# Sums of the score products on GpSimd, a second home for one tile's turned rows, and a last tile in halves

## The chip, the cores and the metric

The kernel runs on one core of one Trainium2 chip. The metric is the time of one execution on the device in microseconds, the median of three runs. PE, DVE, ACT, POOL and SP are the queues of TensorE, VectorE, ScalarE, GpSimd and SyncE; each takes its instructions in the order written, and they meet at semaphores.

## What is computed

Eight batches of 256 rows by 1024 features pass through a gated block: autocorrelation attention, then a dense layer with 16 low-rank experts, each added through tanh of a gate.

```python
corr = ifft(fft(q) * conj(fft(k))).real      # q = layernorm(x), k = v = ctx, by feature column, over 256 positions
w, idx = top_k(corr, 11); w = softmax(w)
out = sum_i w[i] * v[min(idx[i] + pos, 255)]
x = x + tanh(g_xattn) * out
h = layernorm(x)
x = x + tanh(g_ffn) * (h @ W.T + b + sum_e probs[e] * (h @ A[e].T) @ B[e].T)
```

## The kernel before, in words

The transforms over the 256 positions are matmuls with cosine and sine tables, on sums and differences of mirrored rows. The attention part is cut into 16 units (a batch's 512 feature columns each), the dense part into 16 tiles of 128 rows by 1024 features. Every step is a small helper function on its engine, and each engine's helpers are called in an order written out by hand, so the order of the calls is the schedule. A unit's way, with the engine and the line of each helper's instructions:

- Values: fold_values (POOL, L1279 to L1285), round_values (ACT, L563), rest_of_values (POOL, L1289), even_values and odd_values (PE, L275 to L284 and L294 to L296), copied from PSUM into V by copy_even_values and copy_odd_values (ACT, L571, L577).
- Queries: row_sums, row_squares and normalize_queries (ACT), query_scales (POOL, L1243 to L1248), fold_queries (POOL, L1270, L1271), query_spectra (PE, L266).
- Scores: score_products (DVE, L917, L918), **score_sums** (DVE, L922, L923), scores (PE, L307), copy_scores (ACT, L583), unfold_scores (DVE, L928, L930).
- Weights: first_tops and last_tops (DVE), top_softmax and all_exps (ACT), choose (DVE, L958), fold_weights (POOL, L1306), turn_weights (PE, L316), copy_weights (ACT, L615).
- Products and result: even_weights (PE, L321, L322), even_products (DVE, L967, L968), odd_weights (PE, L326, L327), odd_products (DVE, L975, L976), constant_term (ACT, L620), product_sums (POOL, L1312, L1313, over 1024 columns each; DVE for units 0, 14 and 15), outputs (PE, L333, L334), add_outputs (DVE, L991 to L994).

A tile's way: output_sums, output_squares (ACT), row_scales (POOL), normalize_rows (ACT, L639) into xhat, turn_rows (PE, L341), round_rows (ACT, L646, xT_hi) and rest_of_rows (DVE, L1016, xT_lo), ffn_rounded (PE, L354, 32 matmuls) and ffn_rest (PE, L361, 16 matmuls), gated_bias (POOL, L1295), add_ffn (DVE, L1023), store (SP, L177), which also loads the rows of the batch three further on. The two halves of xT, and xhat, have one buffer each; round_rows(j) waits until ffn_rest(j - 1) is through with xT:

```python
act.wait_ge(ft_full, j + 1)
if j > 0:
    act.wait_ge(f_full, j)
```

prepare_weights(0) to (15) builds the dense weight once, a half of a 128-row block each time: PE multiplies the experts (L255), DVE adds W (L908), ACT rounds (L498), POOL takes the rest (L1300). The buffers of A are xhat and gbias, so the bias row is loaded (after_weights on SP) only when PE has done the last of them; the first normalize_rows scales it. PE starts with 13 products of zeros while the first loads come in.

From unit 4 on, PE repeats one round for each k: even_weights(k), turn_rows(k - 3), even_values(k + 2), odd_weights(k), query_spectra(k + 2), ffn_rounded(k - 3), odd_values(k + 2), scores(k + 2), outputs(k), turn_weights(k + 1), ffn_rest(k - 3). DVE and POOL have loops of their own (L1161, L1374) with the same stagger, and ACT's order is written out.

Of the kernel before, what the change touches and what calls it, by code (L numbers as in the profile page):

```python
# [11 lines left out]
P = 128  # L12
# [32 lines left out]
def build(nc, x, xq, ctx_kv, v_last, g_attn, g_ffn, W, bias, A, B, probs, table, value_table, inverse, out):  # L45
    with ExitStack() as ctx:
# [33 lines left out]
        V = sb("V", [P, 2, 4, HALF])  # L80
# [11 lines left out]
        xT_hi, xT_lo = xT[:, 0, :, :], xT[:, 1, :, :]  # L92
# [34 lines left out]
        first_step = sem("first_step")  # L127
        vl2_done, kv_fold, kv_hi, kv_lo = (sem(n) for n in ("vl2_done", "kv_fold", "kv_hi", "kv_lo"))
# [16 lines left out]
        def x_tile(b, r):  # L145
            return xr[:, b % RING, r, :]

# [7 lines left out]
        def _(sp):  # L155
# [18 lines left out]
            def store(j):  # L174
                b, r = j // 2, j % 2
                sp.wait_ge(f_evac, j + 1)
# [31 lines left out]
            load_queries(3)  # L208
            after_weights(2)
            load_values(3)  # L210
            load_queries(4)
            store(0)
            load_values(4)
            store(1)
            store(2)
            load_queries(5)
            load_values(5)
            store(3)
            store(4)
            load_values(6)  # L220
            load_queries(6)
            store(5)
            store(6)
            load_values(7)
            load_queries(7)
            for k in range(7, 15):
                store(k)
            store(15)
            for b in range(BATCH):
                for r in range(2):  # L230
                    sp.wait_ge(st_out[b][r], 16)

        @block.tensor
        def _(pe):
# [110 lines left out]
            def ffn_rounded(j):  # L345
# [5 lines left out]
                for k in range(KD):  # L351
                    for wt in (w_hi, w_lo):
                        for q in range(2):
                            mm(fo_ps[:, q, :], xT_hi[:, k, :], wt[:, k, q * HALF:(q + 1) * HALF],  # L354
                               start=(k == 0 and wt is w_hi), stop=False)

            def ffn_rest(j):
                pe.wait_ge(ft_lo, j + 1)
                for q in range(2):
                    for k in range(KD):  # L360
                        last = mm(fo_ps[:, q, :], xT_lo[:, k, :], w_hi[:, k, q * HALF:(q + 1) * HALF],  # L361
                                  start=False, stop=(k == KD - 1))
                last.then_inc(f_full, 1)

            query_spectra(0)
            even_values(0)
# [4 lines left out]
            prepare_weights(2)  # L371
            query_spectra(1, corr_done, 2)
            even_values(1, vo_evac, 1)
            prepare_weights(3)
            scores(1, qp_done, 4)
            odd_values(1, ve_evac, 2)
            prepare_weights(4)
            turn_weights(0)
            prepare_weights(5)
            even_weights(0, wf_done, 1)  # L380
            prepare_weights(6)
            odd_weights(0, p2e_done, 2)
            even_values(2, vo_evac, 2)
            query_spectra(2, corr_done, 4)
            prepare_weights(7)
            outputs(0, ve_evac, 3)
            turn_weights(1, p2o_done, 2)
            prepare_weights(8)
            even_weights(1, wf_done, 2)
            odd_values(2, x1_step, 3)  # L390
            scores(2, qp_done, 6)
            odd_weights(1, p2e_done, 4)
            prepare_weights(9)
            prepare_weights(10)
            query_spectra(3, corr_done, 6)
            prepare_weights(11)
            outputs(1, vo_evac, 3)
            prepare_weights(12)
            even_values(3, x1_step, 6)
            prepare_weights(13)  # L400
            turn_weights(2, p2o_done, 4)
            odd_values(3, ve_evac, 4)
            even_weights(2, wf_done, 3)
            scores(3, qp_done, 8)
            odd_weights(2, p2e_done, 6)
            query_spectra(4, corr_done, 8)
            even_values(4, vo_evac, 4)
            odd_values(4, ve_evac, 5)
            prepare_weights(14)
            prepare_weights(15)  # L410
            outputs(2, vo_evac, 5)
            scores(4, qp_done, 10)
            turn_rows(0, corr_done, 10)
# [1072 lines left out]
```

## Time and profile before

| | us |
|---|---|
| median of 3 runs | 510.67 (509.52 to 511.95) |
| the profiled execution | 512.31 |
| its span, first to last instruction | 510.5 |
| PE busy in the span | 480.0 (94%) |
| DVE busy | 406.1 (80%) |
| POOL busy | 324.7 (64%) |
| ACT busy | 293.4 (57%) |
| mean granted clock of PE | 0.983 |

The span is what the timeline shows; the execution's time has 1.8 us around it. Busy shares are means over stages: the windows view gives them by stretch. In a timeline, the columns are the start, the duration, the engine, the line and the operation, and in brackets the idle time of the engine before it and what ended it. A granted clock of 1.00 is 2.4 GHz, 0.50 is 1.2 GHz.

### The profile page before, as it was taken

How to read it: one execution, taken by the hardware profiler on the slowest of the kernel's cores; microseconds unless marked ns; L12 is line 12 of the kernel's file. 1: busy time of each engine (PE TensorE's matmuls, PEld its weight loads, DVE VectorE, ACT ScalarE, POOL GpSimd, SP SyncE). 2: the span in 40 equal slices, each digit the busy share in tenths (PEclk: the TensorE clock that was granted, in tenths of full speed). 3: DMA queues.
4: the chain of work that ended last, by engine and by line, in shares of the span. 5: the costliest groups of instructions: out<-in, count | busy, mean ns of one | idle time of the engine just before them, and what ended most of it. 6: DMA issues, size and time to landing. Idle time of an engine off the chain costs nothing.

```text
span 510.5 us, 5956 instructions
## 1 busy us (share of the span) xinstructions
PE 480.0 (94%) x1914; PEld 322.2 (63%) x1914; DVE 406.1 (80%) x705; ACT 293.4 (57%) x592; POOL 324.7 (64%) x244
## 2 busy tenths in 40 slices
PE   8787999884999999999999999999999999999996
PEld 3345454543576767667667767676767667766774
DVE  1599999897689989897989898989898888658210
ACT  4458866577835756595759394939766615520200
POOL 0315879798569794968787879696969751410400
PEclk9898999998799999999999999999999999999999
DMA  7993203107000432024302070206101101011111
GB/s 252 408 379 124 82 0 125 43 40 247 1 0 20 146 121 86 0 83 156 134 1 84 21 268 1 82 2 247 42 31 53 53 31 42 0 42 42 42 41 42
DMA packets 11087, 46.13 MB, mean 90 GB/s; under 512 B 1712, under 2 KB 1712, under 8 KB 9136
## 3 DMA queue, kind: packets, MB, share of 16 engines
q1 hardware_dynamic: 10496, 45.75, 24.0%
q8 instruction: 15, 0.25, 0.2%
q14 instruction: 16, 0.13, 0.1%
q10 hardware_dynamic: 560, 0.00, 0.1%
HBM read 37.36 MB, written 8.39 MB: 90 GB/s over the span
## 4 chain that ended last, share of the span: by engine, by line
PE 76%; POOL 7%; DVE 6%; ACT 5%; DMA 3%; issue 3%; SPq 0%; ACTq 0%; DVEq 0%; POOLq 0%
PE fo_ps L354 22%; PE fo_ps L361 10%; PE vo_ps L333 5%; PE vo_ps L334 5%; PE tq_ps L266 5%; PE tq_ps L307 4%; PE xw_ps L316 3%; PE xw_ps L321 3%; PE xw_ps L326 2%; PE xw_ps L327 2%; PE xw_ps L322 2%; PE tq_ps L341 2%; PE fo_ps L255 2%; DMA pairs<-in_g_ffn 1%; POOL KV_r L1289 1%
## 5 line engine op out<-in xcount | busy, mean ns | idle before, releaser
L354 PE MATMUL fo_ps<-w_hi,xT_r 128*128 128x512 f32 x256 | 85.2, 414 | 2.2 <-ACT xT_r L646 2.2
L354 PE MATMUL fo_ps<-w_lo_r,xT_r 128*128 128x512 f32 x256 | 80.4, 395 | 0.0
L361 PE MATMUL fo_ps<-w_hi,xT_r 128*128 128x512 f32 x256 | 64.3, 403 | 0.0
L354 PEld LDWEIGHTS fo_ps<-w_hi,xT_r 128*128 128x128 f32 x256 | 47.9, 188 | 18.9 <-issue 5.3
L1312 POOL TENSOR_TENSOR WX<-WX 128x1024 f32<-128x1024 f32 x13 | 31.3, 2408 | 41.7 <-DVE WX L976 41.7
L354 PEld LDWEIGHTS fo_ps<-w_lo_r,xT_r 128*128 128x128 f32 x256 | 48.1, 188 | 11.7
L361 PEld LDWEIGHTS fo_ps<-w_hi,xT_r 128*128 128x128 f32 x256 | 47.3, 188 | 11.9 <-issue 1.4
L1306 POOL TENSOR_TENSOR prob<-left 128x512 f32<-128x512 f32 x32 | 40.1, 1273 | 16.7 <-DVE left L958 16.7
L1295 POOL TENSOR_TENSOR xr<-xr,gbias 128x1024 f32<-128x1024 f32 x16 | 38.1, 2382 | 18.5 <-ACT xhat L639 18.5
L1289 POOL TENSOR_TENSOR KV_r<-KV,KV_r 128x1024 fp32r<-128x1024 f32 x15 | 35.7, 2380 | 18.6 <-ACT KV_r L563 18.6
L1023 DVE TENSOR_TENSOR xr<-xr,fo_ps 128x1024 f32<-128x1024 f32 x16 | 19.4, 1215 | 33.3 <-PE fo_ps L361 33.3
L615 ACT ACTIVATE WX<-xw_ps,pairs 128x1024 f32<-128x1024 f32 x16 | 17.8, 1115 | 43.4 <-PE xw_ps L316 43.4
L646 ACT ACTIVATE xT_r<-tq_ps 128x1024 fp32r<-128x1024 f32 x16 | 16.4, 1023 | 37.9 <-PE tq_ps L341 26.1
L1313 POOL TENSOR_TENSOR WX<-WX 128x1024 f32<-128x1024 f32 x13 | 35.8, 2752 | 0.0
L307 PEld LDWEIGHTS tq_ps<-inv,QX 128*128 128x128 f32 x256 | 31.5, 195 | 5.2 <-DVE QX L923 3.2
L333 PE MATMUL vo_ps<-WX,inv 128*128 128x512 f32 x64 | 33.0, 597 | 1.5 <-DVE WX L983 0.8
L307 PE MATMUL tq_ps<-inv,QX 128*128 128x128 f32 x256 | 32.1, 280 | 2.0 <-DVE QX L923 1.9
L923 DVE TENSOR_TENSOR QX<-QX 128x512 f32<-128x512 f32 x16 | 33.0, 2064 | 0.0
L334 PE MATMUL vo_ps<-WX,inv 128*128 128x512 f32 x64 | 32.7, 592 | 0.0
L967 DVE TENSOR_TENSOR WX<-xw_ps,V 128x1024 f32<-128x1024 f32 x16 | 19.6, 1224 | 15.9 <-issue 13.0
L577 ACT ACTIVATE V<-vo_ps 128x1024 f32<-128x1024 f32 x16 | 16.2, 1015 | 25.2 <-PE vo_ps L296 25.2
L571 ACT ACTIVATE V<-vo_ps 128x1024 f32<-128x1024 f32 x16 | 16.3, 1021 | 22.2 <-PE vo_ps L284 22.0
(134 smaller groups left out, 1192.7 us busy)
## 6 DMA issues: line engine op xcount, KB each, us to landing
vt<-in_ctx SPq DMA_DIRECT2D x8, 1024.0 KB, 6.7
xr<-in_x SPq DMA_DIRECT2D x16, 512.0 KB, 3.5
out<-xr SPq DMA_DIRECT2D x16, 512.0 KB, 2.8
xq_sb<-in_xq SPq DMA_DIRECT2D x7, 1024.0 KB, 5.7
vl<-in_v_last SPq DMA_DIRECT2D x8, 512.0 KB, 4.5
w_lo<-in_W SPq DMA_DIRECT2D x8, 512.0 KB, 13.7
xq_sb<-in_xq SPq DMA_DIRECT2D x2, 512.0 KB, 6.2
xr<-in_B SPq DMA_DIRECT2D x1, 1024.0 KB, 13.0
```

The costliest lines, as they stand in the source:

```text
L266: mm(tq_ps[:, n, :], tab[:, c:c + P], src[:, :], start=True, stop=True).then_inc(q_full, 1)
L307: last = mm(tq_ps[:, n, cols], QX[:, plane, cols], inv[:, c:c + P], start=True, stop=True)
L333: mm(vo_ps[:, n, :], inv[:, c0:c0 + P], WX[:, p0, :], start=True, stop=False)
L334: last = mm(vo_ps[:, n, :], inv[:, c1:c1 + P], WX[:, p1, :], start=False, stop=True)
L354: mm(fo_ps[:, q, :], xT_hi[:, k, :], wt[:, k, q * HALF:(q + 1) * HALF], start=(k == 0 and wt is w_hi), stop=False)
L361: last = mm(fo_ps[:, q, :], xT_lo[:, k, :], w_hi[:, k, q * HALF:(q + 1) * HALF], start=False, stop=(k == KD - 1))
L923: tt(QX[:, 2, :], QX[:, 2, :], QX[:, 3, :], ALU.subtract).then_inc(qs_done, 1)
L1289: ptt(KV_r[:, 0::2, :], KV[:, 0::2, :], KV_r[:, 1::2, :].bitcast(F32), ALU.subtract).then_inc(kv_lo, 1)
L1295: ptt(x_tile(j // 2, j % 2), x_tile(j // 2, j % 2), gbias[:, :], ALU.add).then_inc(gb_added, 1)
L1306: ptt(prob[:, :, f * P:(f + 1) * P], left[:, :, 0:P], left[:, :, P:L], op).then_inc(fold_step, 1)
L1312: ptt(WX[:, 0:4:2, :], WX[:, 0:4:2, :], WX[:, 1:4:2, :], ALU.add).then_inc(p2s_done, 1)
L1313: ptt(WX[:, 4:8:2, :], WX[:, 4:8:2, :], WX[:, 5:8:2, :], ALU.subtract).then_inc(p2s_done, 1)
```

## The change

Four things change. Score_sums of units 1 to 14 moves from DVE to POOL, as the same two instructions. V gets a float32r name for the same memory, and tile 14's turned rows go into the half of V that units of even number use, so that round_rows(14) doesn't wait for f_full, and round_rows(15) waits for one tile less. The last tile's add and store are made in two halves. And the order of the helpers is written anew on all five queues. The parts of the diff that the text speaks of:

```diff
-        V = sb("V", [P, 2, 4, HALF])
+        V, V_r = whole_and_split("V", [P, 2, 4, HALF])
...
+        xT_last = V_r[:, 0, :, :].rearrange("p c n -> p (c n)").rearrange("p (s k n) -> p s k n", s=2, n=P)
...
+        def turned(j):
+            return (xT_last if j == 2 * BATCH - 2 else xT)[:, 0, :, :]
...
             def store(j):
                 b, r = j // 2, j % 2
+                if j == 2 * BATCH - 1:
+                    sp.wait_ge(half_added, 1)
+                    sp.dma_start(out[b, r][:, 0:HALF], x_tile(b, r)[:, 0:HALF]).then_inc(half_out, 16)
+                    sp.wait_ge(f_evac, j + 1)
+                    sp.dma_start(out[b, r][:, HALF:D], x_tile(b, r)[:, HALF:D]).then_inc(st_out[b][r], 16)
+                    return
...
             load_queries(3)
+            load_values(3)
             after_weights(2)
-            load_values(3)
-            load_queries(4)
-            store(0)
...
+            for k in range(0, 8):
                 store(k)
+                if k % 2 == 0:
+                    load_queries((k + 8) // 2)
+                    load_values((k + 8) // 2)
```

In ffn_rest of PE, the last matmul of tile 15's first half adds `half_full`. PE's order from prepare_weights(12), new:

```diff
+            even_weights(2, wf_done, 3)
             prepare_weights(12)
+            odd_weights(2, p2e_done, 6)
+            scores(3, qp_done, 8)
+            even_values(4, vo_evac, 4)
             prepare_weights(13)
...
             odd_values(4, ve_evac, 5)
             prepare_weights(14)
+            outputs(2, vo_evac, 5)
+            query_spectra(4, corr_done, 8)
             prepare_weights(15)
...
             turn_weights(3, p2o_done, 6)
             even_weights(3, wf_done, 4)
+            scores(4, qp_done, 10)
+            odd_weights(3, p2e_done, 8)
+            turn_rows(0, corr_done, 10)
             even_values(5, x1_step, 9)
+            odd_values(5, ve_evac, 6)
             query_spectra(5, ft_lo, 1)
...
-            for k in range(4, 11):
+            for k in range(5, 12):
                 even_weights(k, wf_done, k + 1)
                 turn_rows(k - 3, corr_done, 2 * (k + 2))
                 even_values(k + 2, x1_step, 3 * k)
                 odd_weights(k, p2e_done, 2 * (k + 1))
                 query_spectra(k + 2, ft_lo, k - 2)
+                odd_values(k + 2, ve_evac, k + 3)
                 ffn_rounded(k - 3)
-                odd_values(k + 2, ve_evac, k + 3)
                 scores(k + 2, qp_done, 2 * (k + 3))
                 outputs(k, vo_evac, k + 3)
                 turn_weights(k + 1, p2o_done, 2 * (k + 1))
                 ffn_rest(k - 3)
...
             turn_weights(13, p2o_done, 26)
+            ffn_rest(9)
             turn_rows(10, corr_done, 30)
             even_weights(13, wf_done, 14)
...
+            turn_rows(11, corr_done, 32)
             even_weights(14, wf_done, 15)
             ffn_rest(10)
...
             turn_weights(15, p2o_done, 30)
             turn_rows(12, ft_lo, 12)
+            ffn_rest(11)
             even_weights(15, wf_done, 16)
```

Behind `even_weights(15)` PE's order is unchanged: turn_rows(13), ffn_rest(12), outputs(15), ffn_rounded(13), ffn_rest(13), turn_rows(14), ffn_rounded(14), ffn_rest(14), turn_rows(15), ffn_rounded(15), ffn_rest(15). Earlier, prepare_weights 3, 4, 6, 7 and 8 each come a few steps sooner on PE, and odd_weights(0) has prepare_weights(8) ahead of it and prepare_weights(9) behind it. ACT's normalize_rows(0) still stands ahead of copy_scores(4).

```diff
             def round_rows(j):
                 act.wait_ge(ft_full, j + 1)
-                if j > 0:
+                if j == 2 * BATCH - 1:
+                    act.wait_ge(f_full, j - 1)
+                elif 0 < j < 2 * BATCH - 2:
                     act.wait_ge(f_full, j)
...
             def add_ffn(j):
...
+                if j == 2 * BATCH - 1:
+
+                    dve.wait_ge(half_full, 1)
+                    tt(rows[:, 0:HALF], rows[:, 0:HALF], fo_ps[:, 0, :], ALU.add).then_inc(half_added, 1)
+                    dve.wait_ge(f_full, j + 1)
+                    tt(rows[:, HALF:D], rows[:, HALF:D], fo_ps[:, 1, :], ALU.add).then_inc(f_evac, 1)
+                    return
```

The loops of DVE and of POOL:

```diff
-            for k in range(7, 12):
+            for k in range(7, 14):
                 first_tops(k)
                 add_outputs(k - 2)
                 even_products(k - 1)
                 rest_of_rows(k - 4)
                 add_ffn(k - 5)
-                last_tops(k)
                 odd_products(k - 1)
                 score_products(k + 1)
-                score_sums(k + 1)
+                last_tops(k)
                 choose(k)
                 unfold_scores(k + 1)
...
+            def score_sums(u):
+                pool.wait_ge(qp_done, P1_STEPS * (u + 1))
+                ptt(QX[:, 0, :], QX[:, 0, :], QX[:, 1, :], ALU.add).then_inc(qs_done, 1)
+                ptt(QX[:, 2, :], QX[:, 2, :], QX[:, 3, :], ALU.subtract).then_inc(qs_done, 1)
...
-            for k in range(8, 14):
+            for k in range(8, 12):
                 rest_of_values(k)
+                gated_bias(k - 6)
                 fold_queries(k)
-                gated_bias(k - 5)
+                if k % 2 == 1:
+                    query_scales((k + 1) // 2)
                 product_sums(k - 2)
+                score_sums(k)
+                fold_weights(k - 1)
+                fold_values(k + 1)
```

Units 12 to 15 follow the same pattern on POOL, written out; score_sums(15) stays on DVE.

## Rows read from the trace of the kernel before

**Rows 1.** Windows view of two 25 us stretches: busy us (instructions) of PE, PEld, DVE, ACT, POOL, clock

```profile
100.00:125.00 25.00, 17.95 (x69) 10.23 (x67) 21.08 (x42) 18.25 (x40) 22.75 (x18) 0.99 0.47 165
200.00:225.00 25.00, 25.00 (x109) 17.54 (x108) 22.49 (x49) 15.97 (x32) 17.05 (x15) 1.00 0.06 22
```

**Rows 2.** Timeline of PE, one unit's round: start us, us, engine line operation

```profile
266.36 1.02 PE L321 MATMUL xw_ps<-WX,tab 128*128 128x512 f32 x2
270.80 1.07 PE L326 MATMUL xw_ps<-WX,tab 128*128 128x512 f32 x2
283.13 1.95 PE L307 MATMUL tq_ps<-inv,QX 128*128 128x128 f32 x16
292.95 0.59 PE L321 MATMUL xw_ps<-WX,tab 128*128 128x512 f32 x1
```

**Rows 3.** Timeline of PE, ahead of the steady rounds; in brackets idle time before

```profile
41.53 2.85 PE L307 MATMUL tq_ps<-inv,QX 128*128 128x128 f32 x16 [1.94 <-DVE QX L923]
...
84.62 1.12 PE L333 MATMUL vo_ps<-WX,inv 128*128 128x512 f32 x2 [0.65 <-POOL WX L1313]
126.59 1.94 PE L341 MATMUL tq_ps<-tab,xhat 128*128 128x128 f32 x8 [6.56 <-DVE corr L930]
150.83 1.02 PE L333 MATMUL vo_ps<-WX,inv 128*128 128x512 f32 x2
```

**Rows 4.** Windows view of two stretches of 1 us, columns as in rows 1

```profile
44.00:45.00 1.00, 1.00 (x4) 0.84 (x4) 0.62 (x1) 0.86 (x3) 1.00 (x2) 0.50 0.00 0
126.00:127.00 1.00, 0.41 (x2) 0.44 (x3) 0.96 (x3) 1.00 (x3) 1.00 (x2) 0.50 0.00 0
```

**Rows 5.** Timelines of SP's queue and of ACT: the bias row

```profile
115.69 0.43 SPq L186 DMA_DIRECT2D gbias<-in_b  x1
...
121.72 1.15 ACT L625 ACTIVATE gbias<-gbias,pairs 128x1024 f32<-128x1024 f32 x1 [2.58 <-DMA gbias<-in_b]
```

**Rows 6.** Timelines at the end: PE, then DVE and SP's queue

```profile
447.68 1.13 PE L321 MATMUL xw_ps<-WX,tab 128*128 128x512 f32 x2 [0.33 <-ACT WX L615]
480.79 0.73 PE L354 MATMUL fo_ps<-w_hi,xT_r 128*128 128x512 f32 x2 [1.11 <-ACT xT_r L646]
...
505.81 1.22 DVE L1023 TENSOR_TENSOR xr<-xr,fo_ps 128x1024 f32<-128x1024 f32 x1 [10.36 <-PE fo_ps L361]
507.06 0.33 SPq L177 DMA_DIRECT2D out<-xr  x1
```

**Rows 7.** Timeline of DVE, the round of rows 2

```profile
271.74 1.21 DVE L1023 TENSOR_TENSOR xr<-xr,fo_ps 128x1024 f32<-128x1024 f32 x1
274.60 1.21 DVE L975 TENSOR_TENSOR WX<-xw_ps,V 128x1024 f32<-128x1024 f32 x1
276.86 1.22 DVE L917 TENSOR_TENSOR QX<-tq_ps,V 128x1024 f32<-128x1024 f32 x1
279.24 0.83 DVE L922 TENSOR_TENSOR QX<-QX 128x512 f32<-128x512 f32 x1
279.99 2.90 DVE L923 TENSOR_TENSOR QX<-QX 128x512 f32<-128x512 f32 x1
282.81 1.21 DVE L958 SCALAR_TENSOR_TENSOR left<-left,prob 128x1024 f32<-128x1024 f32 x1
```

**Rows 8.** Timeline of POOL, the round of rows 2

```profile
277.11 2.41 POOL L1312 TENSOR_TENSOR WX<-WX 128x1024 f32<-128x1024 f32 x1 [3.54 <-DVE WX L976]
279.47 2.86 POOL L1313 TENSOR_TENSOR WX<-WX 128x1024 f32<-128x1024 f32 x1
```

**Rows 9.** Page, costliest groups: GpSimd sums over 128x512

```profile
L1306 POOL TENSOR_TENSOR prob<-left 128x512 f32<-128x512 f32 x32 | 40.1, 1273 | 16.7 <-DVE left L958 16.7
```

**Rows 10.** Timelines of DVE and POOL, waits in two other rounds

```profile
170.40 2.42 DVE L922 TENSOR_TENSOR QX<-QX 128x512 f32<-128x512 f32 x1
...
172.22 2.86 POOL L1313 TENSOR_TENSOR WX<-WX 128x1024 f32<-128x1024 f32 x1
...
411.54 2.54 DVE L958 SCALAR_TENSOR_TENSOR left<-left,prob 128x1024 f32<-128x1024 f32 x1
```

More of the change, by code:

```diff
@@ L423, in _ @@
             turn_weights(4, p2o_done, 8)
+            turn_rows(1, corr_done, 12)
+            even_weights(4, wf_done, 5)
             ffn_rest(0)
-            for k in range(4, 11):
+            odd_weights(4, p2e_done, 10)
+            even_values(6, x1_step, 12)
+            query_spectra(6, ft_lo, 2)
+            odd_values(6, ve_evac, 7)
+            ffn_rounded(1)
+            scores(6, qp_done, 14)
+            turn_weights(5, p2o_done, 10)
+            outputs(4, vo_evac, 7)
+            ffn_rest(1)
+            for k in range(5, 12):
                 even_weights(k, wf_done, k + 1)
@@ L436, in _ @@
                 ffn_rest(k - 3)
-            even_weights(11, wf_done, 12)
-            turn_rows(8, corr_done, 26)
-            even_values(13, x1_step, 33)
-            odd_weights(11, p2e_done, 24)
-            query_spectra(13, ft_lo, 9)
-            odd_values(13, ve_evac, 14)
-            ffn_rounded(8)
-            scores(13, qp_done, 28)
-            outputs(11, vo_evac, 14)
-            turn_weights(12, p2o_done, 24)
-            ffn_rest(8)
             even_weights(12, wf_done, 13)
@@ L687, in _ @@
+            double_last(1)
+            prepare_weights(4)
+            copy_scores(1)
+            copy_odd_values(1)
+            row_squares(1)
+            copy_weights(0)
+            prepare_weights(5)
+            round_values(2)
+            prepare_weights(6)
+            top_softmax(1)
+            normalize_queries(2)
+            all_exps(1)
             constant_term(0)
+            copy_even_values(2)
+            prepare_weights(7)
             normalize_queries(3)
-            all_exps(1)
@@ L718, in _ @@
+            all_exps(2)
+            double_last(2)
+            prepare_weights(10)
+            copy_even_values(3)
+            copy_weights(2)
+            copy_odd_values(3)
+            output_sums(0)
+            round_values(4)
+            prepare_weights(11)
+            normalize_queries(4)
+            copy_scores(3)
+            prepare_weights(12)
+            constant_term(2)
+            copy_even_values(4)
+            normalize_queries(5)
             copy_odd_values(4)
-            prepare_weights(11)
@@ L1139, in _ @@
             first_tops(5)
+            even_products(4)
             add_outputs(3)
[L1141 removed]
             rest_of_rows(1)
+            odd_products(4)
             add_ffn(0)
[L1144 removed]
             score_products(6)
[L1146 removed]
             last_tops(5)
```

475 lines of the change are left out of this document (213 added, 262 removed).

## The prediction

> **What bounds the kernel now.** I read the windows view first: from 150 us to 350 us every stretch looks like the second of [rows 1], PE busy for all of its 25 us at full clock, while DVE has 22.5 and POOL 17.1. PE's own timeline shows the same as a pattern: even_weights (L321) comes back after 292.95 - 266.36 = 26.59 us [rows 2], with no gap between. The change takes no matmul away, so a round can't get shorter than 26.59 us; it can only get longer, if an operand comes late. Then I read PE's timeline of the rest. Ahead of the rounds PE waits: 17.95 of 25 us busy between 100 and 125, with POOL at 22.75 [rows 1]. Its largest wait is 6.56 us before turn_rows(0), and outputs(3), where the packed stretch begins, starts at 150.83 [rows 3]. Behind two of the gaps the granted clock is at the lower level, 1.2 GHz: near 44 us, after PE waited 1.94 us at 41.53 [rows 3], and near 126 [rows 4]. The 6.56 us come from ACT's order: copy_scores(4) is queued behind normalize_rows(0), and that behind the bias row, which SP issues at 115.69 and which is used at 121.72 [rows 5]. At the end PE waits 1.11 us for each of the last two tiles' rounding (480.79 is one), and after its last matmul come one add of 1.22 us and a store, issued at 507.06 [rows 6], that ends the span of 510.5.
>
> **The steady rounds (k = 5 to 12).** All times here are from the start of even_weights(k), 266.36 in [rows 2]. The new PE order of a round holds the same work and puts odd_values ahead of ffn_rounded, so scores(k+2) is due where it was: 283.13 - 266.36 = 16.8 [rows 2]. Odd_weights still ends at 270.80 + 1.7 = 6.2 to 6.4.
> DVE: add_ffn runs from 271.74 for 1.21, so it is done at 6.5. Before, last_tops stood next (272.95 to 274.60, 1.65 us), now odd_products does: start 6.5 instead of 8.2. It takes 276.86 - 274.60 = 2.26, score_products 279.24 - 276.86 = 2.38 [rows 7]; they end at 11.1. Last_tops is done at 12.8, and choose (L958) is next.
> POOL: product_sums(k) starts 277.11 - 274.60 = 2.5 after odd_products, at 9.0. The first instruction takes 279.47 - 277.11 = 2.36, the second as much if nothing disturbs it [rows 7, 8]: done at 13.8. Score_sums(k+2) is queued behind it: two instructions of the size of fold_weights, 1.27 us each [rows 9], so 16.3. Against 16.8 that leaves 0.4 us: by this alone nothing is lost.
> But choose asks at 12.8, in the middle of product_sums. Its two inputs are both in SBUF, and such DVE instructions don't run beside POOL's: L922 asked at 170.40 and took 2.42, until L1313 began at 172.22 and 0.6 beyond; choose itself once took 2.54 instead of 1.21 [rows 10, 7]. And when POOL's instruction ends, it is the waiting DVE that goes first, though POOL has its next ready: L1313 takes 2.86 instead of 2.4 in each of these rounds, longer by what L922 still had to run [rows 8, 10]. So choose runs from 13.8 to about 14.9 and score_sums ends at 17.4; scores starts at 17.5, 0.7 late. The chain closes on itself (PE's odd_weights, DVE, POOL, scores, then outputs, turn_weights, ffn_rest and the next even_weights), so nothing gives it back: 8 rounds (scores 7 to 14) by 0.7 are **+5.6 us**. Bounds: 0 (score_sums gets in first) and 1.2 per round, +9.6, if choose's whole 1.21 counts and the 0.4 isn't there. I take the middle value, as L922's rows show just this. The Trainium skill (SBUF — State Buffer, "SBUF: two separate sides") says that the one of the two engines that starts first holds the shared ports for its whole instruction; who starts first when both wait it leaves open, and only the rows decide.
> On DVE score_sums cost 0.83 + 2.90, mostly waiting [rows 7]; that is removed from an engine that is not the bound, worth nothing in a packed round. The Trainium skill (GPSIMD Engine Reference, "Engine selection") would leave two-input adds on VectorE, GpSimd being about twice slower; here DVE's pair takes 3.7 us and POOL's 2.5. By the page's ratio against DVE's undisturbed time the move would cost over a microsecond on this path, more than the 0.4 us that is free.
>
> **Ahead of the rounds.** Up to outputs(3) both orders hold the same PE work. I walked the new orders of all four engines by the durations of the rows. New stations: outputs(1) at 84.6 (before 84.62), outputs(2) at 111.9, prepare_weights(15) ends at 118.8, turn_weights(3) at 120.6, turn_rows(0) at 130.2, ffn_rounded(0) at 137.3 (with odd_values(5) done), outputs(3) at 146.6 against 150.83 [rows 3]: -4.2. A step of the walk as an example: scores(3) ends at 105.2, and from there to turn_weights(3) one thing follows another: copy and unfold 2.2 us, the tops, softmax and exponentials 8.6, choose 2 (it waits for POOL), fold_weights 2.5; PE has seven groups (13.6 us) queued in the meantime and then waits 1.8. The 6.56 us split up: four groups of PE work now stand between the last prepare_weights and turn_rows(0). SP's queue works against it: load_values(3) is moved ahead of the bias load and waits for POOL's fold_values(5) (about 116), and prepare_weights(15) is later, so the bias lands near 125.5 instead of 121.7 [rows 5]. Stores 0 to 7 are now each followed on SP by loads that wait for later steps; they are due a round later, so I cost that at nothing, the cover being that round. POOL gets 2.5 us more for each unit where it was busy 22.75 of 25 [rows 1, 9]. The walk leaves PE gaps of about 2.7 us before odd_weights(0), 2.4 before outputs(1) and 2.7 before even_values(3), each longer than the 1.94 us after which the clock had fallen [rows 3, 4]. Before, windows of 1 us show half rate from 42 to 46 (44 is one of them) and from 125 to 134 (126 is one) [rows 4]; PE does half as much in them, so it lost 2 and 4 us. I count one fall more than the walk has, +1.9. Sum **-2.3 us**; bounds: -8 (the 6.56 and the clock behind it all gone), and +4 (three such falls, each a loss of 2, and 2 for POOL).
>
> **The end.** The second home for tile 14 lets round_rows(14) and (15) skip a wait for f_full that is over anyway: PE issues turn_rows(14) only behind ffn_rest(13), as before. So the two 1.11 us stay; 0, where -2.2 would be the most. Ffn_rest now stands between turn_weights and even_weights of units 13 and 15, covering a wait like the 0.33 at 447.68 [rows 6] (about 0.5 with the pipeline), and unit 14 gets one: -0.5. The last add is halved, the first half lying under PE's last eight matmuls: 1.22 to about 0.7, -0.5. The last store moves half the bytes; 510.5 - 507.06 = 3.4 bounds it between 0 and -1.7, I take -0.6, since most of a small store is not its bytes. Sum **-1.6 us**.
>
> **Sum.** 5.6 - 2.3 - 1.6 = +1.7. The profiled execution took 512.31 (span 510.5, 1.8 around it), so it would be 514.0; it lay 1.64 above the median of the three runs, 510.67, so the median comes to **512.4**. About 0.5% (2.6 us) is what a measurement of this kernel can tell from no change: 508.1 to 513.2 is "same".
>
> **Rivals.**
> A (forecast, 0.50): as above, own range 509 to 515.5.
> B, faster (0.32): choose doesn't delay score_sums, since it comes outside product_sums or loses the turn. For it: only 0.4 us decide, and exp_done could come late; against it: L1313's 2.86 in every round. Without the 5.6: 506.8.
> C, clearly slower (0.18): A's wait, and in the stage up to 90 us PE falls to 1.2 GHz behind each of the three gaps instead of one. It decides once those gaps are over 2 us; for it: the fall after 1.94; against it: a walk that errs by 0.7 us closes one of them, and shorter gaps, as the 0.65 us at 84.62 [rows 3], had no fall behind them. Two more falls by 1.9: 512.4 + 3.8 = 516.2.
> That the second home does nothing is in all three; if it did save both waits, each time were 2.2 lower.
>
> **How the numbers follow.** Faster by over 0.5%: 0.75 of B, 0.1 of A, 0.29. Slower: 0.35 of A, most of C, 0.33. Same: the rest, 0.38. The range takes B's lower part (a head at -5) and C's centre: 504.5 to 517.
>
> **What would show it.** A: in PE's timeline scores of units 7 to 14 idle about 0.7 us behind POOL's score sums, even_weights every 27.3 us, POOL's first score sum over 2 us long, choose about 2 us. B: 26.6 us rounds and full windows. Head: outputs(3) near 148.5; the clock in the windows from 40 to 100. End: both 1.11 us waits still there, 3.9 us instead of 4.7 from the last matmul to the end. Wrong altogether, if rounds stay 26.6 and outputs(3) comes after 151.

## The result and the profile after

The changed kernel takes **516.7 us** (median of 4 runs, 516.14 to 517.42) against 510.1 for the kernel before (4 runs): ratio **1.0127, 95% interval 1.0091 to 1.0163**. It is slower by 6.6 us; the forecast was 512.4, in a range that ends at 517.0, so the measured median lies only 0.3 us inside it. The profiled execution took 516.14, its span is 514.0.

TensorE's timeline at the start of a round, and GpSimd's and VectorE's ahead of it (start, duration, engine, line; in brackets the idle time before and what ended it):

```profile
267.72 1.02 PE L331 MATMUL xw_ps<-WX,tab 128*128 128x512 f32 x2
...
285.06 2.05 PE L317 MATMUL tq_ps<-inv,QX 128*128 128x128 f32 x16 [0.40 <-POOL QX L1309]
...
295.00 1.02 PE L331 MATMUL xw_ps<-WX,tab 128*128 128x512 f32 x2
```

```profile
276.75 2.41 POOL L1303 TENSOR_TENSOR WX<-WX 128x1024 f32<-128x1024 f32 x1 [3.19 <-DVE WX L990]
279.13 2.40 POOL L1304 TENSOR_TENSOR WX<-WX 128x1024 f32<-128x1024 f32 x1
281.49 2.28 POOL L1308 TENSOR_TENSOR QX<-QX 128x512 f32<-128x512 f32 x1
283.73 1.28 POOL L1309 TENSOR_TENSOR QX<-QX 128x512 f32<-128x512 f32 x1
```

```profile
277.63 1.21 DVE L932 TENSOR_TENSOR QX<-tq_ps,V 128x1024 f32<-128x1024 f32 x1
...
280.62 2.00 DVE L972 SCALAR_TENSOR_TENSOR left<-left,prob 128x1024 f32<-128x1024 f32 x1
```

Scores of unit k + 2 is the matmul group of L317, and the two sums are L1308 and L1309. The round is 27.28 us long where it was 26.59 [rows 2]. Choose (L972) asks at 280.62, in the middle of the second weight sum (L1304, which ends at 281.53), and takes 2.00 us; the first score sum (L1308), queued behind, takes 2.28 where its twin L1309 takes 1.28. In the rounds of 226.62 and 336.05 choose asks about 1.1 us later and the second sum is the long one (2.30 and 2.28). Scores waits 0.39 to 0.69 us for the sums in all 8 rounds. The bracket shows less than the round loses (0.40 of 0.69 here): the idle time counts from the modelled end of the matmul before, and when nothing is missing the next matmul starts ahead of that end.

Ahead of the rounds, the waits view of TensorE from 15 to 152 us:

```profile
PE xw_ps L326 <- POOL prob L1297: 6.0, 3, 2.9
PE xw_ps L336 <- DVE WX L982: 4.0, 3, 2.5
PE xw_ps L331 <- ACT WX L627: 3.7, 3, 1.3
PE vo_ps L285 <- DVE xr L1008: 2.7, 1, 2.7
PE vo_ps L304 <- ACT V L583: 2.4, 2, 1.2
PE vo_ps L285 <- DVE KV_r L1077: 2.4, 1, 2.4
PE vo_ps L343 <- POOL WX L1304: 2.3, 1, 2.3
PE tq_ps L351 <- DVE corr L944: 0.2, 1, 0.2
```

The columns behind the names are the sum, how often, and the longest. The single wait of 6.56 us [rows 3] is down to 0.2, but 23.7 us of others stand there. Outputs(3) starts at 150.39, only 0.44 earlier than in [rows 3].

Behind one of the longest waits the granted clock is at the lower level for about 3.5 us, behind another it isn't. TensorE's timeline and windows (length, busy, instructions, granted clock, DMA share, GB/s):

```profile
53.88 2.02 PE L336 MATMUL xw_ps<-WX,tab 128*128 128x512 f32 x2 [2.52 <-DVE WX L982]
...
65.71 1.09 PE L326 MATMUL xw_ps<-tab,prob 128*128 128x128 f32 x8 [2.86 <-POOL prob L1297]
```

```profile
54.00:55.00 1.00, 1.00 (x2) 0.50 0.00 0
...
66.00:67.00 1.00, 1.00 (x9) 1.00 0.89 377
```

The other stretch at the lower level is from 125 to 129, behind waits of 1.99 and 1.20 us; behind those of 2.27 (at 85.81) and 2.73 us (at 92.23) the clock stays at 1.00.

The end:

```profile
486.10 0.73 PE L364 MATMUL fo_ps<-w_hi,V_r 128*128 128x512 f32 x2 [1.11 <-ACT V_r L660]
```

```profile
508.97 0.69 DVE L1039 TENSOR_TENSOR xr<-xr,fo_ps 128x512 f32<-128x512 f32 x1 [8.50 <-PE fo_ps L371]
510.77 0.69 DVE L1041 TENSOR_TENSOR xr<-xr,fo_ps 128x512 f32<-128x512 f32 x1 [1.11 <-PE fo_ps L371]
```

The wait of 1.11 us stands as in [rows 6], although the rounding now writes V_r, the second home; a second one stands at 499.26. The last add ends at 511.46 and the span at 514.0, 2.5 us behind it, against 510.5 - 507.03 = 3.5 before [rows 6]. From the end of the last matmul it is 3.3 us, where the forecast had 3.9.

### The profile page after: what moved, and what is told of

Same layout as the page of the kernel before. It is cut to its first block, busy times and chain, and to the rows that moved or that the text cites. A ratio compares the mean times of both kernels' runs of the same rounds, so it can differ in the third digit from the quotient of the medians.

```text
span 514.0 us, 5957 instructions
## 1 busy us (share of the span) xinstructions
PE 478.1 (93%) x1914; PEld 318.7 (62%) x1914; DVE 373.8 (73%) x678; ACT 293.0 (57%) x592; POOL 357.9 (70%) x272
## 4 chain that ended last, share of the span: by engine, by line
PE 66%; POOL 15%; DVE 6%; issue 5%; DMA 4%; ACT 2%; SPq 1%; DVEq 0%; POOLq 0%; ACTq 0%
PE fo_ps L364 12%; PE fo_ps L371 11%; PE vo_ps L343 5%; PE vo_ps L344 5%; PE tq_ps L317 5%; POOL WX L1303 4%; POOL WX L1304 4%; PE tq_ps L276 4%; PE fo_ps L265 3%; PE xw_ps L326 3%; POOL QX L1309 3%; PE xw_ps L336 3%; PE xw_ps L331 2%; PE xw_ps L337 2%; DMA prob<-in_value_table 2%
## 5 line engine op out<-in xcount | busy, mean ns | idle before, releaser
L364 PE MATMUL fo_ps<-w_hi,xT_r 128*128 128x512 f32 x240 | 77.2, 403 | 1.1 <-ACT xT_r L660 1.1
L364 PE MATMUL fo_ps<-w_lo_r,xT_r 128*128 128x512 f32 x240 | 75.4, 395 | 0.0
L371 PE MATMUL fo_ps<-w_hi,xT_r 128*128 128x512 f32 x240 | 60.5, 404 | 0.0
L364 PEld LDWEIGHTS fo_ps<-w_hi,xT_r 128*128 128x128 f32 x240 | 44.9, 188 | 14.2 <-issue 1.9
L364 PEld LDWEIGHTS fo_ps<-w_lo_r,xT_r 128*128 128x128 f32 x240 | 45.1, 188 | 11.0
L371 PEld LDWEIGHTS fo_ps<-w_hi,xT_r 128*128 128x128 f32 x240 | 44.3, 188 | 11.2 <-issue 1.4
L1303 POOL TENSOR_TENSOR WX<-WX 128x1024 f32<-128x1024 f32 x13 | 31.3, 2404 | 26.9 <-DVE WX L990 26.5
L1297 POOL TENSOR_TENSOR prob<-left 128x512 f32<-128x512 f32 x32 | 41.9, 1328 | 8.1 <-DVE left L972 8.1
L942 DVE TENSOR_TENSOR corr<-corr,tq_ps 128x512 f32<-128x512 f32 x16 | 11.0, 685 | 47.1 <-ACT corr L595 47.1
L595 ACT ACTIVATE corr<-tq_ps 128x512 f32<-128x512 f32 x16 | 9.5, 596 | 53.9 <-PE tq_ps L317 53.9
L317 PEld LDWEIGHTS tq_ps<-inv,QX 128*128 128x128 f32 x256 | 30.6, 192 | 10.1 <-POOL QX L1309 7.8
L317 PE MATMUL tq_ps<-inv,QX 128*128 128x128 f32 x256 | 32.2, 279 | 3.6 <-POOL QX L1309 3.6
L972 DVE SCALAR_TENSOR_TENSOR left<-left,prob 128x1024 f32<-128x1024 f32 x16 | 29.3, 1834 | 6.7 <-ACT prob L620 6.5
L1044 DVE TENSOR_TENSOR xr<-xr,fo_ps 128x1024 f32<-128x1024 f32 x15 | 18.2, 1212 | 20.0 <-PE fo_ps L371 19.8
L1304 POOL TENSOR_TENSOR WX<-WX 128x1024 f32<-128x1024 f32 x13 | 31.7, 2439 | 0.0
```

Source lines behind the costliest of these rows:

```text
L317: last = mm(tq_ps[:, n, cols], QX[:, plane, cols], inv[:, c:c + P], start=True, stop=True)
L364: mm(fo_ps[:, q, :], turned(j)[:, k, :], wt[:, k, q * HALF:(q + 1) * HALF], start=(k == 0 and wt is w_hi), stop=False)
L371: last = mm(fo_ps[:, q, :], turned_rest(j)[:, k, :], w_hi[:, k, q * HALF:(q + 1) * HALF], start=False, stop=(k == KD - 1))
L972: stt(out=left[:, :, :], in0=left[:, :, :], scalar=0.95 * GONE, in1=prob[:, :, :], op0=ALU.is_le, op1=ALU.mult).then_inc(fold_step, 1)
L1297: ptt(prob[:, :, f * P:(f + 1) * P], left[:, :, 0:P], left[:, :, P:L], op).then_inc(fold_step, 1)
L1303: ptt(WX[:, 0:4:2, :], WX[:, 0:4:2, :], WX[:, 1:4:2, :], ALU.add).then_inc(p2s_done, 1)
```

## Executions differ in their head

One thing has to be known before spans are compared. The program up to scores(6) is the same in the kernel before and in the one with halves alone (below), yet two executions differ by 3.45 us there. The windows view of TensorE from 16 to 24 us, of the kernel before and then of the one with halves alone (length, busy, instructions, granted clock, DMA share, GB/s):

```profile
16.00:24.00 8.00, 6.27 (x15) 0.79 1.03 413
```

```profile
16.00:24.00 8.00, 5.92 (x17) 1.00 1.03 414
```

In some executions the clock is at 1.2 GHz for a part of this stretch, in others it isn't, and later half-rate stretches shift too. The profile that the prediction read was of an execution of the dearer kind (clock 0.983). So the marks of all kernels are set side by side here, from TensorE's timelines: the starts of scores(0) and scores(6), the 8 rounds from scores(6) to scores(14), and from there to the end of the span.

| kernel | clock | scores(0) | scores(6) | 8 rounds | to the end | span |
|---|---|---|---|---|---|---|
| before | 0.983 | 28.05 | 175.91 | 213.64 | 120.95 | 510.5 |
| before, again | 0.984 | 27.95 | 175.15 | 213.66 | 120.89 | 509.7 |
| halves alone | 0.993 | 26.79 | 172.46 | 213.67 | 119.37 | 505.5 |
| halves, home, half release | 0.993 | 26.71 | 172.51 | 213.70 | 117.09 | 503.3 |
| changed | 0.993 | 25.96 | 175.75 | 218.45 | 119.80 | 514.0 |
| changed, choose waits | 0.987 | 27.66 | 178.39 | 213.86 | 120.35 | 512.6 |
| changed, sums 7 to 14 on DVE | 0.997 | 25.98 | 175.32 | 213.88 | 120.40 | 509.6 |
| changed, all sums on DVE | 0.990 | 27.56 | 178.20 | 214.85 | 120.45 | 513.5 |
| changed, home used | 0.997 | 26.31 | 175.36 | 218.43 | 120.41 | 514.2 |

In this table every kernel with the old orders has its scores(6) at 172.5 or 175.2 to 175.9, every one with the new orders at 175.3 to 175.8 or 178.2 to 178.4. (Of the runs below that aren't in it, the one with the score sums first has 178.92; those whose queue order or early sums differ have other values, given with them.) At a mean clock of 0.993 the change is therefore +3.3 (head), +4.8 (rounds) and -1.1 (end), +7.0 together; timed executions at 0.993 agree: 516.14 and 516.32 for the changed kernel, 508.84 to 509.16 for the one before. The 3.3 is an estimate: one mean clock can stand for losses at different places, and the two executions with the new orders at 0.997 have scores(6) only 0.4 us earlier than the one at 0.993.

## Experiments

The first four are edits of the changed kernel and ran beside each other; the kernel before had a median of 509.55 us there.

**Choose waits for the score sums.** One wait is added in choose(u):

```diff
                 dve.wait_ge(exp_done, TILES * (u + 1))
+                if 6 <= u < 14:
+                    dve.wait_ge(qs_done, P1_STEPS * (u + 2))
```

> The changed kernel with one wait more: for units 6 to 13 the masking of the exponentials (choose, VectorE) also waits until GpSimd has made both score sums of the next unit. Nothing is moved. Theory (choose, asked in the middle of GpSimd's sums, makes the first score sum take 2.28 us instead of 1.28 and so brings scores(7) to scores(14) 0.7 us late): both score sums take 1.28 us, no wait ahead of scores(7) to scores(14), rounds of 26.6 instead of 27.30 us, so about 5.6 us off the 516.7 of the changed kernel: 511 (510 to 512.5), ratio to the kernel before about 1.002. Rival 1 (GpSimd's line of sums is too long by itself, whoever disturbs it): first score sum 1.28 us, but the rounds stay at 27.2 to 27.3 and the time at 516 to 517. Rival 2 (choose, now about 3.5 us later, makes the folded weights late for turn_weights): the wait at scores goes and one of 0.5 us or more stands before turn_weights; 515 to 518.

513.72 us (512.52 to 514.96, 6 runs), ratio 1.0074 (1.0046 to 1.0101). GpSimd's timeline:

```profile
282.18 1.31 POOL L1310 TENSOR_TENSOR QX<-QX 128x512 f32<-128x512 f32 x1
283.43 1.32 POOL L1311 TENSOR_TENSOR QX<-QX 128x512 f32<-128x512 f32 x1
286.19 2.49 POOL L1299 TENSOR_TENSOR prob<-left 128x512 f32<-128x512 f32 x2 [1.44 <-DVE left L974]
```

VectorE's:

```profile
284.89 1.23 DVE L974 SCALAR_TENSOR_TENSOR left<-left,prob 128x1024 f32<-128x1024 f32 x1 [3.62 <-POOL QX L1311]
```

The sum takes 1.31 instead of 2.28, scores waits nowhere, and the rounds take 213.86 instead of 218.45. An added wait makes the kernel faster: this is the forecast's mechanism, shown, and rival 1 falls. VectorE sits idle for 3.62 us ahead of choose, fold_weights starts 0.6 us behind scores instead of beside it, and rival 2's wait at turn_weights doesn't come. The median fell by 3.0 and not by 5.6. The rounds gave back 4.6: the eight lay 5.65 above 8 times 26.60, and 1.06 is left, in rounds of up to 27.02 in which query_spectra starts late, right behind fold_queries on GpSimd (in the longest, L1264 ends at 274.89 and L276 starts at 274.94). That this comes out at the 213.65 of the kernel before is chance, for there the first round is 27.4 long and the others 26.60. After scores(14) 0.5 comes back; at a clock of 0.993 that leaves 512.52 against 516.14 and 516.32, 3.7 us less.

**Score sums 7 to 14 back on VectorE.**

```diff
             score_products(7)
+            score_sums(7)
...
                 score_products(k + 1)
+                score_sums(k + 1)
```

and the calls for units 7 to 14 taken off GpSimd's list.

> The changed kernel, with the score sums of units 7 to 14 put back on VectorE right behind the score products, as the kernel before had them; everything else of the changed kernel (its orders on all engines, second home, halves) stays. Theory (the move of the sums is the whole loss of the rounds): rounds of 26.6 us, no wait ahead of scores, 8 x 0.7 = 5.6 us less than the changed kernel: 511 (510 to 512.5). Rival (the other orders of the change, those of the first 150 us and the queue of stores above all, cost the time): rounds between 27.0 and 27.3 us and 514.5 to 517.

513.77 us (511.84 to 515.25, 7 runs), ratio 1.0068 (1.0043 to 1.0094); rounds 213.88. On VectorE the pair costs 0.84 and 2.89 us again, as in [rows 7], and no matmul waits for it. It gives just what the wait in choose gives; here too two rounds of 27.1 have a wait for fold_queries (0.23 and 0.26 us). The time lies above the 510 to 512.5 of the text, below its rival's. Both edits leave about 4 us to the kernel before, which the rounds can't explain.

**Score sums ahead of the weight sums** on GpSimd, units 7 to 14:

```diff
-                product_sums(k - 2)
                 score_sums(k)
+                product_sums(k - 2)
```

> The changed kernel with GpSimd's two helpers in the other order for units 7 to 14: the score sums ahead of the weight products' sums. Theory (GpSimd has 2 x 2.4 + 2 x 1.28 us of sums between VectorE's last product and the matmuls, and choose costs it 1 us wherever it falls): the wait ahead of scores goes, and outputs, 1.9 us after the start of scores, wait about 0.5 to 1 us for the weight sums instead, for GpSimd idles 2.1 us until the score products are there; rounds 27.0 to 27.8 us, 515 to 520. Rival (only the place of the sums beside choose matters, and outputs have slack enough): rounds of 26.6 us, 511.

526.59 us (525.1 to 529.62), ratio 1.0327 (1.0291 to 1.0362), 8 rounds in 224.66, 28.1 each: 6.6 us over the range of either text. The first weight sum now carries choose's microsecond, 3.39 us instead of 2.41, and outputs wait for the second (2.37 us in one round, 0.15 to 1.00 in six others); in four rounds query_spectra also wait 0.55 to 0.71 us for fold_queries, which the text didn't have:

```profile
289.20 3.39 POOL L1303 TENSOR_TENSOR WX<-WX 128x1024 f32<-128x1024 f32 x1
292.55 2.35 POOL L1304 TENSOR_TENSOR WX<-WX 128x1024 f32<-128x1024 f32 x1
```

```profile
294.95 1.12 PE L343 MATMUL vo_ps<-WX,inv 128*128 128x512 f32 x2 [0.18 <-POOL WX L1304]
...
310.17 1.13 PE L276 MATMUL tq_ps<-eq,tab 128*128 128x512 f32 x2 [0.71 <-POOL oq L1262]
```

The microsecond goes to whichever GpSimd instruction is next when choose has asked; what it costs in time depends on who waits for that instruction.

**The second home used.** TensorE's order at the end:

```diff
-            ffn_rest(13)
             turn_rows(14, ft_lo, 14)
+            ffn_rest(13)
             ffn_rounded(14)
-            ffn_rest(14)
             turn_rows(15, ft_lo, 15)
+            ffn_rest(14)
             ffn_rounded(15)
```

> The changed kernel with TensorE's order at the end changed so that the second home is used: turn_rows(14) goes ahead of ffn_rest(13), and turn_rows(15) ahead of ffn_rest(14). Theory (the second home gave nothing because turn_rows still follows ffn_rest, so both waits of 1.11 us for the rounding stand): both waits of 1.1 us before ffn_rounded(14) and ffn_rounded(15) go, at most 0.6 us of wait for the normalised row comes back, end 1.6 to 2.2 us earlier: 514.8 (514.3 to 515.3). Rival (the waits are set by VectorE or ScalarE work that comes no earlier): another wait of about 1 us takes their place and the time stays at 516 to 517.

518.62 us (516.42 to 519.58, 5 runs), ratio 1.0162 (1.0131 to 1.0193). The rival's mechanism holds:

```profile
486.03 0.70 PE L364 MATMUL fo_ps<-w_hi,V_r 128*128 128x512 f32 x2 [1.48 <-DVE xr L1044]
```

The rounding is early, and in its place TensorE waits 1.48 us, twice, for VectorE's add to free the accumulators fo_ps. The home removes a wait behind which a longer one stands. Scores(14) to the end takes 120.41 against the changed kernel's 119.80; the median lies 1.6 us above the rival's range, and what adds the rest isn't shown.

The next four ran together (before: 510.59 us). **The kernel before, again:**

> The kernel before, unchanged, for a second profile. The profiled execution of the first took 512.31 us at a mean clock of 0.983, while its timed runs have a median of 509.6 to 510.1. Theory (the profile read for the forecast was of an execution with about 2.5 us more clock falls than usual, and the head that it shows is longer than usual): an execution of 509 to 510.5 us, scores(6) at 173 to 174 us instead of 175.91, rounds and end as before within 0.3 us. Rival (all executions have the same head, and the difference lies elsewhere): scores(6) at 175.5 to 176.2.

511.55 us at a clock of 0.984, scores(6) at 175.15: neither text was met fully. It was again an execution of the dearer kind; the cheaper kind showed in the halves' profile, with scores(6) at 172.46.

**Kernel before, score sums 7 to 14 on GpSimd** behind product_sums and taken off VectorE's list, in the old orders:

```diff
                 product_sums(k - 2)
+                score_sums(k)
```

> The kernel before with one part of the change alone: the score sums of units 7 to 14 are made by GpSimd, right behind its sums of the weight products, in the orders of the kernel before. Theory (this part costs the same in either kernel): rounds of 27.3 us, 8 of them 218.4 instead of 213.6 us, so about 4.8 us over the kernel before, ratio 1.009 (1.007 to 1.011); first score sum over 2 us. Rival (the loss in the rounds comes from the new orders as well): rounds of 26.6 to 27.0 us, ratio 1.000 to 1.005.

539.4 us (535.91 to 540.92), ratio 1.056 (1.0527 to 1.0592): both texts are wrong by far, though the first score sum does take over 2 us (2.25). Last_tops still stands ahead of odd_products on VectorE, so GpSimd's chain starts 1.7 us later in the round. Its second score sum ends at 293.78, and scores waits:

```profile
293.84 2.98 PE L307 MATMUL tq_ps<-inv,QX 128*128 128x128 f32 x16 [2.07 <-POOL QX L1314]
```

Windows of all engines (length; busy of PE, PEld, DVE, ACT, POOL; then the granted clock):

```profile
292.00:294.00 2.00, 0.16 (x1) 0.17 (x2) 0.00 (x0) 0.82 (x1) 1.92 (x3) 1.00 0.00 0
294.00:296.00 2.00, 2.00 (x14) 2.00 (x15) 0.00 (x0) 0.00 (x0) 1.84 (x4) 0.69 0.00 0
296.00:298.00 2.00, 2.00 (x6) 1.28 (x6) 0.52 (x1) 0.60 (x1) 2.00 (x3) 0.50 0.00 0
298.00:300.00 2.00, 2.00 (x6) 0.80 (x5) 1.93 (x6) 0.00 (x0) 2.00 (x3) 0.96 0.00 0
```

The 2.07 us are followed by half rate until about 298, which costs another 1.7 (2.0 us times 0.31, 0.50 and 0.04): the round is 30.62 us long. In the changed kernel's rounds, waits of 0.4 to 0.7 us had no fall behind them.

**All score sums on VectorE** in the changed kernel: only orders, home and halves are left of the change. To the edit of the second experiment it adds

```diff
             score_products(u)
+            score_sums(u)
```

for each of units 1 to 6, with their calls taken off GpSimd's list.

> The changed kernel with all its score sums (units 1 to 14) back on VectorE right behind the score products, so that the new orders, the second home and the halves are all that is left of the change. Put beside the second experiment, where only units 7 to 14 went back (513.8 us). Theory (the first 175 us are longer because GpSimd, with the sums of units 1 to 6 as well, is late with the folded weights and the weight sums): 2 to 4 us less than the second experiment, 510 to 512, with the GpSimd waits of 2 us and more before turn_weights and outputs shorter. Rival (the new orders, made for sums on GpSimd, cost the time by themselves): no gain over the second experiment, 513.5 or more, for VectorE is then late instead.

515.1 us (513.23 to 515.58), ratio 1.0082 (1.0057 to 1.0106). My theory falls: taking the sums of units 1 to 6 off GpSimd gains nothing. At the start of the head a wait of 1.67 us for VectorE's part of prepare_weights is new and the one for fold_weights(0) falls from 1.14 to 0.62; from odd_weights(0) on, TensorE's waits keep their names and sizes within 0.2 us:

```profile
68.07 1.09 PE L326 MATMUL xw_ps<-tab,prob 128*128 128x128 f32 x8 [2.86 <-POOL prob L1305]
```

That is the 2.86 us of the changed kernel's list, without a score sum on GpSimd. The longer head is due to the new orders, not to the score sums on GpSimd.

**Kernel before with the last tile in halves**, as the change has it (half_full, half_added, half_out).

> The kernel before with only the last tile in halves (half signals, half adds, half stores). Theory (the halves are worth 0.9 to 1.4 us at the end, for the last store is then half as long, and touch nothing else): 508.2 to 508.8 against 509.6, ratio 0.9975 (0.997 to 0.9985), and 3.3 instead of 4.7 us from the last matmul to the end. Rival (each part of the store has its own fixed time, and nothing is won): ratio 1.000.

508.92 us (507.34 to 510.6, 12 runs), ratio 0.9974 (0.9955 to 0.9993); scores(14) to the end 119.37 instead of 120.95, **-1.6**, of which 0.5 is the shorter last add and 1.0 the time behind it (2.5 instead of 3.5 us). The text had 0.9 to 1.4.

The last four ran together (before: 510.04 us). **Kernel before, score sums 1 to 6 on GpSimd**, each called right ahead of fold_weights(u - 1) and taken off VectorE.

> The kernel before with one part of the change alone: the score sums of units 1 to 6 are made by GpSimd, each ahead of fold_weights of the unit before, and those of units 7 to 14 stay on VectorE; all other orders are those of the kernel before. Theory (the first 175 us are longer in the changed kernel because GpSimd, which makes the folded weights and the weight sums for TensorE, has these sums too): scores(6) 2 to 4 us later than in the kernel before at the same mean clock (172.5 us at 0.993, 175.2 to 175.9 at 0.984), rounds and end as before; 512 to 514 us, ratio 1.004 to 1.008. Rival (VectorE is the late one there, and gains what GpSimd takes over): scores(6) unchanged or up to 2 us earlier; 508 to 510.5 us.

544.5 us (542.44 to 544.84), ratio 1.0659 (1.0634 to 1.0683). The direction was right, the size wrong by 30: scores(1) waits 9.12 us, scores(5) 6.02, and scores(6) comes at 206.89.

```profile
42.80 0.19 POOL L1237 TENSOR_SCALAR rstd<-rstd 128x2 f32<-128x2 f32 x1 [8.23 <-ACT scrap L527]
...
45.23 2.25 POOL L1311 TENSOR_TENSOR QX<-QX 128x512 f32<-128x512 f32 x1
```

Ahead of the sum, GpSimd's queue stands 8.23 us at query_scales(1), waiting for ScalarE. What is put on a queue inherits its waits; so in the old orders, at this place, the sums cost far more than they free.

**Home, halves and half release**, from the kernel before. To halves, home and the order above comes:

```diff
+                elif j >= 2 * BATCH - 2:
+                    for q in range(2):
+                        pe.wait_ge(half_added if q == 0 else f_evac, j - 13 if q == 0 else j)
+                        for k in range(KD):
+                            for wt in (w_hi, w_lo):
+                                mm(fo_ps[:, q, :], turned(j)[:, k, :], wt[:, k, q * HALF:(q + 1) * HALF],
...
-                if j == 2 * BATCH - 1:
+                if j >= 2 * BATCH - 3:
```

> The kernel before with the last tile in halves (508.9 us by itself), the second home, TensorE's turn_rows(14) ahead of ffn_rest(13) and turn_rows(15) ahead of ffn_rest(14), and one thing that is in neither kernel: tiles 13 and 14 are added in halves too, and TensorE does the rounded products of tiles 14 and 15 one half of the columns after the other, so that it waits for one freed half of the accumulators instead of both. Theory (behind the wait for the rounding stands one of 1.5 us for the accumulators, and both go only together): no wait over 0.2 us left before ffn_rounded(14) and ffn_rounded(15), 2 to 2.4 us less than with the halves alone, 506.7 (506.2 to 507.2), ratio 0.993. Rival (the first half is freed too late as well, or another wait follows): 0 to 1 us less, 508 to 508.9.

**506.87 us** (505.11 to 508.37, 6 runs), ratio **0.9932 (0.9906 to 0.9957)**: faster than both kernels. Scores(14) to the end takes 117.09, another -2.3; no wait over 0.2 us is left before ffn_rounded(14) and (15), one of 0.46 is new at turn_rows(14), and VectorE adds the first half while TensorE is still on the second:

```profile
487.14 0.69 DVE L1052 TENSOR_TENSOR xr<-xr,fo_ps 128x512 f32<-128x512 f32 x1 [8.26 <-PE fo_ps L384]
488.90 0.69 DVE L1054 TENSOR_TENSOR xr<-xr,fo_ps 128x512 f32<-128x512 f32 x1 [1.06 <-PE fo_ps L384]
```

Whether the half release gives part of this without the second home wasn't run.

**Kernel before with SyncE's new order** alone (the hunk of the diff that moves load_values(3) and the stores).

> The kernel before with one part of the change alone: SyncE's queue of loads and stores in the new order (load_values(3) ahead of after_weights(2), then queries and values of a batch behind every second store). Theory (the loads come early enough in either order, and the head of the changed kernel is longer through the orders of the computing engines): the same time within 0.3 per cent, 508.5 to 511, scores(6) at 172.5 to 176 by the mean clock as before. Rival (the bias, needed by GpSimd and ScalarE, lands 6.4 us later and values of later batches come late): scores(6) 2 us or more later, 511.5 to 514.

516.34 us (514.52 to 518.51), ratio 1.0121 (1.0094 to 1.0149): the rival holds, and more: its range ended at 514. The bias is issued at 116.00, behind the loads of values, which wait until 114.01, and is used at 125.45:

```profile
125.45 1.15 ACT L620 ACTIVATE gbias<-gbias,pairs 128x1024 f32<-128x1024 f32 x1 [8.29 <-DMA gbias<-in_b]
```

```profile
130.31 1.94 PE L336 MATMUL tq_ps<-tab,xhat 128*128 128x128 f32 x8 [12.28 <-DVE corr L925]
```

The wait before turn_rows(0), 6.56 in [rows 3], is 12.28. The issue is only 0.3 us later than in [rows 5]; what is longer is the way from issue to landing, 9.4 us against 6.0, with a load of 1024 KB issued 1.6 us ahead of it. That the two loads share the transfer engines is the likely reason, but no run isolates it.

**The changed kernel with SyncE's old order.**

> The changed kernel with SyncE's queue of loads and stores in the order of the kernel before; all else as changed. Theory (the queue is not what makes its first 175 us about 3 us longer): 516 to 517.5 us, scores(6) at 175.5 to 176 at a mean clock of 0.993. Rival (it is): 513 to 514.5 us, scores(6) at 172.5 to 173.5 at that clock.

542.14 us (540.62 to 545.41), ratio 1.0633 (1.0602 to 1.0664). Neither text: scores(6) comes at 179.37, so the head gains nothing, but two rounds are 38.8 and 38.2 us long. ScalarE's timeline in the first:

```profile
304.71 1.06 ACT L536 ACTIVATE scrap<-xq_sb 128x1024 bf16<-128x1024 f32 x1 [13.32 <-DMA xq_sb<-in_xq]
```

The new ScalarE order asks for the queries of a batch before the old queue has loaded them; copy_weights, queued behind, reaches TensorE 9.3 us late.

## Why the forecast came out low

**The rounds (+5.6 forecast).** The step is right: that the waiting choose goes ahead of GpSimd's next sum, the 0.7 us a round, a score sum over 2 us (2.28) and choose at about 2 (2.00) all came as written, and the wait put ahead of choose takes them away. The size is 4.8: the eight rounds from scores(6) to scores(14) were not 8 times 26.59 before, but 213.64, as the first (scores(6) to scores(7)) already took 27.42; it is 27.19 after.

**The head (-2.3 forecast) is the step that failed.** Between the two profiled executions it measured -0.4 at outputs(3) and -0.2 at scores(6), at equal clock +3.3. Two errors add up. First, the walk: it had outputs(1) at 84.6, turn_weights(3) at 120.6, turn_rows(0) at 130.2 and outputs(3) at 146.6 (148.5 with the extra fall of the clock); they came at 85.81, 123.19, 133.85 and 150.39. The three gaps it named were there (2.52, 2.27 and 2.73), but it didn't name the 2.86 us at 65.71 and five of 1.2 at copies. Second, the base: outputs(3) at 150.83 in the profile of before belongs to an execution with half rate near 20 us and a long stretch at 125 to 134; the same program in the cheaper kind has outputs(3) at 147.41 (profile of the halves alone). The extra fall (+1.9) wasn't a difference either: from 115 to 140 us the cheaper kind of before has a clock of 0.86, and the changed kernel 0.93 twice, there and from 40 to 65, the same loss (3.5 us). Of the +3.3, 3.0 stand at outputs(3) already, and the waits view has +2.0 (23.7 against 21.7 between 15 and 152 us); where the rest lies, the rows don't say. Which of the new orders of TensorE, VectorE, ScalarE and GpSimd costs it stays open: they depend on each other, as the two SyncE experiments show. That the score sums on GpSimd aren't it is shown, and that undoing SyncE's order alone gains nothing there.

**SyncE's queue** was right in the direction: the bias was issued at 122.08 instead of 115.69 and used near 129.5. In the old orders that costs 6 us; in the new ones the work put before turn_rows(0) covers it: 0.21 us of wait is left. My cover of one round for the stores' place holds with the new orders; with ScalarE's new order the old place would cost 25 us.

**The end (-1.6 forecast)** measured -1.1. The home was worth 0, as argued, but the bound put beside it, -2.2 if the room were free in time, was not what the home alone could give: used, it leaves 1.48 us for the accumulators. The halves gave -1.6 where -1.1 was forecast, so the new end order gave about +0.4 by subtraction instead of -0.5: a wait of 0.67 before odd_weights(13) is new. In the edits of the changed kernel in the table scores(14) to the end takes 120.35 to 120.45, by which it would be +1.0.

**The median.** I took 1.64 off for the profiled execution's place. For the kernel before, that execution lies 1.7 to 2.8 above the medians measured since; the changed kernel's profiled execution lies 0.6 below its own. So the 4.3 us between 512.4 and 516.7 are, from profile to profile, +2.1 in the head (-0.2 for -2.3), -0.8 in the rounds, +0.4 at the end and +0.3 around the span, and 2.2 for the place of the two profiled executions among the others.

**The rivals and the range.** B had only the choice of turn against it, and fell with it. C came near in number (516.2), not in mechanism: of the three gaps one has half rate behind it (2.52 us, at 53.88), those of 2.27 and 2.73 don't. The upper end of the range, 517, was there for C's centre, so that 516.7 lies inside is luck: the mechanism that bought the room didn't come, and a head 5.6 us longer than forecast, at equal clock, did.

## What to carry to other kernels

Before an instruction with two SBUF inputs moves from VectorE to GpSimd, look at what VectorE asks for while GpSimd is busy: the waiting one went first in all eight rounds here, and GpSimd's next instruction paid 1.0 us. An added wait that moves the request behind the sums took 4.6 us off eight rounds here. A walk through a dozen interlocked steps erred by 3.8 us, more than the effect sought; and one profile's head is one execution's, so look at the granted clock of it before subtracting from it. When a wait is removed at the end of a chain, ask what comes next: the early room helped only once the accumulators were free early, too, and both together gave 2.3 us. A load moved ahead of another on a queue can delay its landing more than its issue (3.4 us and 0.3 us here).

## What was not expected of the hardware

The same program can lose 2.7 to 3.5 us up to scores(6) in one execution and not in another, by where the clock falls to 1.2 GHz. In the old orders with sums on GpSimd, a wait of 2.07 us on TensorE was followed by half rate and the round was 4.0 us longer; waits of 0.4 to 0.7 in the changed kernel lengthened their rounds by 0.7 to 1.0, at a granted clock of 1.00. The length of the wait alone doesn't decide: in the changed kernel's head half rate followed a wait of 2.52 us, but not those of 2.27, 2.73 and 2.86. And in the kernels where GpSimd makes the score sums of units 1 to 6, the execution's time is 2.1 to 2.2 us longer than the span instead of 1.8 (516.14 and 514.0 with them; 540.92 and 539.1 without); what these 0.4 us are stays open.
